# Reordering the fill of a software-pipelined cross-attention and gated feed-forward kernel: query stores ahead of key transfers, a second low-part buffer, a second bank for the maxima, and gating weights in column blocks

### What does this kernel compute?

```python
def _L0_xattn_ref(q, k, v, Wc, bc):
    # qh: b, group, head, s, d;  kh = vh: b, group, t, d
    scores = jnp.einsum('bghsd,bgtd->bghst', qh, kh) * scale      # scale = 32 ** -0.5
    probs = jax.nn.softmax(scores, axis=-1)
    out = jnp.einsum('bghst,bgtd->bghsd', probs, vh)
    out = out.transpose(0, 3, 1, 2, 4).reshape(b, s, D_MODEL)
    return out @ Wc.T + bc

def _L0_ffn_ref(x, w_gating, w_linear):      # _qdot: both operands to E4M3, result in BF16
    ff_gate = _qdot(x, w_gating[0])          # 512 -> 2048
    gate_value = jax.nn.gelu(ff_gate)
    ff1 = _qdot(x, w_gating[1])              # 512 -> 2048
    return _qdot(gate_value * ff1, w_linear) # 2048 -> 512

x = x + _L0_xattn_ref(_layernorm(x), ctx_512, ctx_512, Wc, bc)
x = x + _L0_ffn_ref(_layernorm(x), w_gating, w_linear)
```

### What was edited?

In the fill, the DMA queue's program now issues the stores of the step's queries first, then the spreading of its keys, then the way back of the queries, and the load of the keys two batches ahead last; the output layer's weights and bias are loaded one step later, the second context load two steps later. The low part of the queries has two buffers and two semaphores in place of one. The scores for the maxima alternate between banks 5 and 1 in place of bank 5 alone, and their matmuls and reductions stand at other places among a step's work. The gating weights are cut in eight column blocks of 256 hidden columns of both matrices (the host lays them out so), each with its own semaphore, loaded one step later than the row blocks were; the first quad's `up` blocks wait for the block that they read. The split of the output layer's weights stands one step later on ScalarE and VectorE, and the bias is added two steps later. In the periods only one thing moves: for i of 0 and 1 the transpose of the maxima of batch a + i + 1 stands behind `down(f + i, 0)` on TensorE, and not ahead of it.

```diff
     RING = 6
     XS = 3
+    WB = 8
     EXPS = "natural_log_exp_and_others"
     GELU = "gelu_apprx_tanh_and_others"
...
-        wg8 = sb("wg8", [P, 2, KC, HID], FP8)
+        wg8 = sb("wg8", [P, WB, 2, KC, HID // WB], FP8)
         wl8 = sb("wl8", [P, MC, D], FP8)
         wcT_hi = sb("wcT_hi", [P, J, D], F32R)
...
         xn = sb("xn", [P, D], F32)
         xT_hi = [sb(f"xT_hi{i}", [P, D], F32R) for i in range(R)]
-        xT_lo = sb("xT_lo", [P, D], F32R)
+        xT_lo = [sb(f"xT_lo{i}", [P, D], F32R) for i in range(2)]
         kraw = [sb(f"kraw{i}", [KR, G * S], F32) for i in range(2)]
         kT = [sb(f"kT{i}", [P, G * S], F32R) for i in range(R)]
...
         c_pool, c_dve, wc_in, bc_in, wct_hi, wct_lo = map(sem, (
             "c_pool", "c_dve", "wc_in", "bc_in", "wct_hi", "wct_lo"))
-        wg_in, wl_in = sem("wg_in"), sem("wl_in")
+        wg_in = [sem(f"wg_in{i}") for i in range(WB)]
+        wl_in = sem("wl_in")
         x_in = [[sem(f"x_in{i}_{k}") for k in range(R)] for i in range(XS)]
         ctx_ld = [sem(f"ctx_ld{i}") for i in range(2)]
...
         qlo_in = [sem(f"qlo_in{i}") for i in range(R)]
         qhi_out = [sem(f"qhi_out{i}") for i in range(R)]
-        qlo_out = sem("qlo_out")
+        qlo_out = [sem(f"qlo_out{i}") for i in range(2)]
         khi_done, klo_done = map(sem, ("khi_done", "klo_done"))
         kraw_in = [sem(f"kraw_in{i}") for i in range(2)]
...
                 if s >= R:
                     sp.wait_ge(sc_done, G * (s - R) + G)
-                sp.dma_start(lo_scratch[s % R], xT_lo[:].bitcast(F32)).then_inc(qlo_out, 16)
+                sp.dma_start(lo_scratch[s % R], xT_lo[s % 2][:].bitcast(F32)).then_inc(qlo_out[s % 2], 16)
             def queries_hi_back(s):
...
             def queries_lo_back(s):
-                sp.wait_ge(qlo_out, 16 * (s + 1))
+                sp.wait_ge(qlo_out[s % 2], 16 * (s // 2 + 1))
                 sp.dma_start(qT[s % R][HD:2 * HD].rearrange("d j g t -> d j (g t)").bitcast(F32),
                              lo_scratch[s % R].rearrange("(j d) c -> d j c", j=J)).then_inc(qlo_in[s % R], 16)
...
                 if j < R:
                     load_x(R + j)
+                if filled(j):
+                    queries_hi(j)
+                    queries_lo(j)
+                    keys_spread(j)
+                    queries_hi_back(j)
+                    queries_lo_back(j)
                 if j < FILL:
                     load_keys(j + 2)
-                if filled(j):
-                    keys_spread(j)
-                    queries_hi(j)
-                    queries_lo(j)
-                    queries_hi_back(j)
-                    queries_lo_back(j)
-                if j == 0:
+                if j == 1:
                     sp.dma_start(wc_f32, wc_t_in.rearrange("p (j n) -> p j n", j=J)).then_inc(wc_in, 16)
                     sp.dma_start(bc_rows[:], bc.rearrange("(a n) -> a n", a=1).broadcast_to([P, D])).then_inc(bc_in, 16)
-                if j == 0:
+                if j == 2:
                     load_ctx(1)
                 if filled(j - 1):
...
             def load_gating(k):
-                mat, c = k // KC, k % KC
-                pool.dma_start(wg8[:, mat, c, :], w_gating[mat, c * P:(c + 1) * P, :]).then_inc(wg_in, 16)
+                pool.dma_start(wg8[:, k].rearrange("p a c n -> p (a c n)"), w_gating[k]).then_inc(wg_in[k], 16)
             def load_linear(c):
...
             rstd_first(1)
             for j in range(STEPS):
-                if filled(j - 1):
-                    load_gating(j - 1)
+                if filled(j - 2):
+                    load_gating(j - 2)
                 if first_quad(j - 4):
                     rstd_second(j - 4)
                 if filled(j + 2):
                     rstd_first(j + 2)
-                if filled(j):
-                    bias(j)
                 if filled(j - 3) and j - 3 < 6:
                     attn_low(j - 3)
+                if filled(j - 2):
+                    bias(j - 2)
                 if j == FILL + 1:
                     attn_low(6)
...
                 if filled(j - 3):
                     reciprocal(j - 3)
-                if j == 2:
-                    for c in range(J):
-                        weights_hi(c)
                 if filled(j - 2):
                     exp(j - 2, 0)
                     exp(j - 2, 1)
+                if j == 3:
+                    for c in range(J):
+                        weights_hi(c)
                 if filled(j - 3) and j - 3 < 6:
                     attn_high(j - 3)
...
                     pe.wait_ge(qhi_done, s + 1)
                 if filled(s):
-                    b = bank[5]
-                    if g >= 1:
-                        pe.wait_ge(max_done, G * s + g)
-                    elif s >= 1:
+                    b = bank[1] if g % 2 else bank[5]
+                    if g >= 2:
+                        pe.wait_ge(max_done, G * s + g - 1)
+                    elif g == 0 and s >= 1:
                         pe.wait_ge(nT_done, s)
+                    elif g == 1 and s >= 1:
+                        pe.wait_ge(max_done, G * s)
+                        if s >= 5:
+                            pe.wait_ge(xqT_done, s - 4)
                 elif i < 2:
                     b = max_bank
...
                 if s >= 1:
                     pe.wait_ge(attn_done, s)
-                if s == 0:
-                    pe.wait_ge(wct_lo, J)
                 if s % R == 0 and s >= FILL:
                     pe.wait_ge(max_done, G * s + 2 * G)
...
                 if m == 0:
                     pe.wait_ge(xqT_done, R * (q + 1))
-                    if q == 0:
-                        pe.wait_ge(wg_in, 16 * 2 * KC)
+                if q == 0 and m % 2 == 0:
+                    pe.wait_ge(wg_in[m // 2], 16)
                 if m == 0 and q == 0:
                     pe.wait_ge(qlo_done, FILL)
...
                     pe.wait_ge(gelu_done, t - 1)
                 for c in range(KC):
-                    mm = nc.tensor.matmul(g_bank[m % 2][:], wg8[:, 0, c, m * P:(m + 1) * P], xqT[q % 2][:, c, :],
+                    mm = nc.tensor.matmul(g_bank[m % 2][:], wg8[:, m // 2, 0, c, m % 2 * P:(m % 2 + 1) * P], xqT[q % 2][:, c, :],
                                           start=(c == 0), stop=(c == KC - 1))
                 mm.then_inc(upg_done, 1)
...
                     pe.wait_ge(act_done, t - 1)
                 for c in range(KC):
-                    mm = nc.tensor.matmul(f_bank[m % 2][:], wg8[:, 1, c, m * P:(m + 1) * P], xqT[q % 2][:, c, :],
+                    mm = nc.tensor.matmul(f_bank[m % 2][:], wg8[:, m // 2, 1, c, m % 2 * P:(m % 2 + 1) * P], xqT[q % 2][:, c, :],
                                           start=(c == 0), stop=(c == KC - 1))
                 mm.then_inc(upf_done, 1)
...
                 if j == 2:
                     pe.wait_ge(c_dve, 3)
+                if filled(j - 1):
+                    scores_for_max(j - 1, 1)
                 if filled(j - 3):
                     values(j - 3)
-                if filled(j - 1):
-                    scores_for_max(j - 1, 1)
+                if first_quad(j - 4):
+                    projection(j - 4, 0)
+                if filled(j - 1):
+                    scores_for_max(j - 1, 2)
                 if filled(j - 2):
                     scores(j - 2, 0)
                     scores(j - 2, 1)
                 if first_quad(j - 4):
-                    projection(j - 4, 0)
-                if filled(j - 1):
-                    scores_for_max(j - 1, 2)
+                    projection(j - 4, 1)
+                if filled(j - 1):
+                    scores_for_max(j - 1, 3)
                 if filled(j - 2):
                     scores(j - 2, 2)
-                if first_quad(j - 4):
-                    projection(j - 4, 1)
-                if filled(j - 1):
-                    scores_for_max(j - 1, 3)
                 if first_quad(j - 4):
                     projection(j - 4, 2)
...
                         scores(a + i, 0)
                         scores(a + i, 1)
-                        if i < 2:
-                            maxima_turned(a + i + 1)
                     if quad(n):
                         down(f + i, 0)
                     if quad(n + 2):
-                        if i == 2:
-                            maxima_turned(a + 3)
+                        if i < 3:
+                            maxima_turned(a + i + 1)
                         if i < 2:
                             scores_for_max(a + i + 2, 0)
...
             def queries_lo(s):
                 dve.wait_ge(qhi_done, s + 1)
-                if s >= 1:
-                    dve.wait_ge(qlo_out, 16 * s)
-                nc.vector.tensor_tensor(xT_lo[:], q_bank_of(s)[:], xT_hi[s % R][:].bitcast(F32),
+                if s >= 2:
+                    dve.wait_ge(qlo_out[s % 2], 16 * (s // 2))
+                nc.vector.tensor_tensor(xT_lo[s % 2][:], q_bank_of(s)[:], xT_hi[s % R][:].bitcast(F32),
```

(35 more changed lines are left out.)

### What did one profiled run look like?

How to read it: one execution, slowest core, us unless ns; L and a number is a source line. 1 busy time by engine, 2 the same in 40 slices (tenths; PEclk the granted TensorE clock), 3 DMA queues, 4 the chain that set the end, 5 groups by cost and what they waited for, 6 DMA issues and landing times.

```text
span 1240.0 us, 18518 instructions
## 1 busy us (share of the span) xinstructions
PE 1175.9 (95%) x5875; PEld 594.1 (48%) x5952; DVE 859.2 (69%) x1418; ACT 608.3 (49%) x1058; POOL 289.7 (23%) x405
## 2 busy tenths in 40 slices
PE   2576999999999999999999999999999999999998
PEld 1253554545455454545545454554545455454543
DVE  4675777767677776767777676777767677775532
ACT  1343556464645646464564545446454544645332
POOL 3233223222222322222232222223222222321100
PEclk9987999999999999999999999999999999999999
DMA  7977834525353452625345262534525353350000
GB/s 214 188 162 148 165 112 133 158 90 177 89 165 113 131 159 90 184 81 167 111 132 159 91 179 87 164 114 129 161 91 179 87 163 114 114 168 35 1 35 34
DMA packets 100160, 157.22 MB, mean 127 GB/s; under 512 B 15840, under 2 KB 27104, under 8 KB 99936
## 3 DMA queue, kind: packets, MB, share of 16 engines
q1 hardware_dynamic: 96800, 152.89, 41.3%
q0 software_dynamic: 3264, 3.15, 3.2%
HBM read 97.78 MB, written 50.33 MB: 119 GB/s over the span
## 4 chain that ended last, share of the span: by engine, by line
PE 91%; DMA 3%; issue 2%; DVE 2%; SPq 1%; ACT 0%; POOL 0%; DVEq 0%
PE bank L672 18%; PE bank L648 17%; PE bank L656 17%; PE bank L620 14%; PE bank L583 6%; PE bank L562 5%; PE bank L597 5%; PE bank L601 4%; PE bank L527 2%; DMA lo_scratch<-xT_lo 1%; PE bank L632 1%; PE bank L570 1%; DVE negmax L802 1%; DMA qT<-negmaxT 1%; SPq L212 1%
## 5 line engine op out<-in xcount | busy, mean ns | idle before, releaser
L802 DVE TENSOR_REDUCE negmax<-bank 128x4 f32<-128x512 f32 x256 | 174.1, 690 | 137.6 <-PE bank L562 137.2
L444 ACT ACTIVATE gate<-bank 128x512 bf16<-128x512 f32 x256 | 151.9, 593 | 239.1 <-PE bank L648 235.9
L648 PE MATMUL bank<-xqT,wg 128*128 128x512 bf16 x990 | 257.1, 381 | 1.8
L656 PE MATMUL bank<-xqT,wg 128*128 128x512 bf16 x981 | 255.9, 379 | 1.7 <-DVE act_raw L852 0.2
L672 PE MATMUL bank<-wl,act_raw 128*128 128x512 fp8e4 x1024 | 250.3, 381 | 0.0
L410 ACT ACTIVATE probs<-bank 128x512 f32<-128x512 f32 x256 | 138.7, 591 | 145.1 <-PE bank L583 145.0
L852 DVE TENSOR_TENSOR act_raw<-bank,gate 128x512 fp8e4<-128x512 f32 x256 | 174.5, 683 | 36.0 <-PE bank L656 28.8
L562 PE MATMUL bank<-kbd,xT_hi 128*128 128x512 f32 x256 | 136.1, 532 | 23.0 <-DMA kbd<-kT 13.0
L656 PEld LDWEIGHTS bank<-xqT,wg 128*128 128x128 fp8e4 x1024 | 99.0, 98 | 122.6 <-DVE act_raw L852 5.0
L320 POOL TENSOR_TENSOR attn_lo<-attn,attn_hi 128x512 fp32r<-128x512 f32 x64 | 82.7, 1292 | 307.2 <-ACT attn_hi L424 307.2
L672 PEld LDWEIGHTS bank<-wl,act_raw 128*128 128x128 fp8e4 x1024 | 87.9, 98 | 117.2 <-issue 31.8
(11 more groups left out here) (54 smaller groups left out, 1368.9 us busy)
## 6 DMA issues: line engine op xcount, KB each, us to landing
qT<-hi_scratch SPq DMA_DIRECT2D x128, 256.0 KB, 3.8
x_t<-in_x SPq DMA_DIRECT2D x64, 256.0 KB, 3.0
kbd<-kT SPq DMA_DIRECT2D x256, 64.0 KB, 3.1
hi_scratch<-xT_hi SPq DMA_DIRECT2D x64, 256.0 KB, 2.0
lo_scratch<-xT_lo SPq DMA_DIRECT2D x64, 256.0 KB, 2.5
qT<-lo_scratch SPq DMA_DIRECT2D x64, 256.0 KB, 3.3
out<-out_t SPq DMA_DIRECT2D x64, 256.0 KB, 2.0
kraw<-in_ctx_turned SPq DMA_DIRECT2D x192, 64.0 KB, 2.4
```

The costliest lines, as they stand in the source:

```text
L444: nc.scalar.activation(gate[t % 2][:], g_bank[t % 2][:], ACT.Gelu_apprx_tanh).then_inc(gelu_done, 1)
L648: mm = nc.tensor.matmul(g_bank[m % 2][:], wg8[:, 0, c, m * P:(m + 1) * P], xqT[q % 2][:, c, :], start=(c == 0), stop=(c == KC - 1))
L656: mm = nc.tensor.matmul(f_bank[m % 2][:], wg8[:, 1, c, m * P:(m + 1) * P], xqT[q % 2][:, c, :], start=(c == 0), stop=(c == KC - 1))
L802: nc.vector.tensor_reduce(negmax[s % 2][:].rearrange("p (j g) -> p g j", j=J)[:, g, :], b[:].rearrange("p (j t) -> p j t", j=J), AX.X, ALU ...
```

### How fast was the old version?

| | before |
|---|---|
| median of 3 runs | 1238.6 us (1237.37 to 1243.53) |
| profiled execution, its own time / span in the trace | 1242.09 us / 1240.0 us |
| mean granted TensorE clock, share of full | 0.988 |
| PE (TensorE matmuls) busy | 1175.9 us (95%) |
| DVE (VectorE) busy | 859.2 us (69%) |
| ACT (ScalarE) busy | 608.3 us (49%) |
| POOL (GpSimd) busy | 289.7 us (23%) |
| DMA queue of SyncE, share of 16 engines' span | 41.3% |

### What was predicted before the run?

The prediction took TensorE to bound the kernel nearly everywhere, with room only in the fill. Its sum was 9 us for store landings plus 4 for the maxima, less 1 for later keys: 12 us, giving 1226 us, from 1216 to 1237.

### Did it help?

Change in run time: -0.75%.

| | before | after |
|---|---|---|
| median of six runs | 1240.04 us (1237.37 to 1243.53) | 1230.78 us (1226.65 to 1232.84) |
| profiled execution, own time / span | 1242.09 / 1240.0 us | 1229.52 / 1227.7 us |
| PE busy | 1175.9 us | 1175.5 us |
| first `up` matmul starts | 125.78 us | 113.37 us |
| from there to the end of the span | 1114.2 us | 1114.3 us |

The ratio is 0.9925, with a 95% interval of 0.9912 to 0.9939: 9.3 us less. The two profiled executions lie further apart, 12.3 us, and all of that lies ahead of the first `up`; the periods take the same time to 0.1 us.

A forecast was written before the change was run, and what follows sets the result against it.

The forecast's parts named there:

- the query stores that land earlier: Fill: second low buffer and new order take the low queries' store off the path, about 3 us a landing, 9 us.
- the second bank: Fill: takes most of TensorE's 9.3 us of waits for the maxima, of which 4 us count on the path.
- keys that come later: Fill: the keys' spread, now behind the stores, makes TensorE's waits (13.0 us) grow; 1 us is taken off the gain.
- half of a landing: Fill: about half of each low store's landing (5.87 and 6.66 us) counts, about 3 us, over three pairs of steps.
- only the fill has room: TensorE binds nearly everywhere else; in the first four slices (124 us) 50 to 62 us of it are idle.
- the move in the periods is worth nothing: Periods: moving the transpose of the maxima gains nothing where TensorE doesn't wait, 0.2 us in all between 260 and 1150 us.
- feared loss by the later transposes: Periods: late maxima's row holds scores, 28 turns in 14 periods lose 0.75 us each, 21 us, giving 1248 us; slower 0.06.
- How the stores held the fill: Fill: with one buffer the next step's subtraction waits for the low queries' store behind the keys' transfers, 5.87 and 6.66 us.
- one block lands behind the fill: Gating weights at the fill's end: one block or two, at 3.3 us a block, now lands behind the fill.
- DMA as what stays: Fill: DMA stays busy 93 to 105 us of the 124, no byte less is moved, so at most some 20 us can be had.

### Why was the prediction right?

The forecast was 1226 us from 1216 to 1237, that is 12 us faster; 9.3 us were measured. The sum was 9 us for the query stores that land earlier, 4 for the second bank, less 1 for keys that come later. The first term came out, the other two didn't, so that the sum came near is in part luck.

**The main cause: the order in which the DMA queue's program issues a fill step's transfers.** With that order alone changed (stores of the queries first, then the spread of the keys, the load of later keys last) the kernel took 1230.56 us against 1239.14, ratio 0.9926 (0.9911 to 0.9941); the whole change has 0.9925 (0.9912 to 0.9939). The forecast had 9 us for this term, measured are 8.6 us with the order alone, 11.1 us with the second low buffer beside it. Its size is luck in part too: it counts half of a landing, over three pairs of steps, where the chain of waits shows two such landings and no row gives the half.

**That only the fill has room, and that the move in the periods is worth nothing: right.** From the first `up` to the end the two profiles have 1114.2 and 1114.3 us. The feared loss by the later transposes, 0.75 us each (a price that no row gave), isn't there.

**How the stores held the fill: half right.** The forecast read from the chain of waits that the store of the low queries lands late behind the keys, and that the one low buffer then holds the next step's subtraction. The late landing is what the new order cured; the buffer didn't have to be doubled for it. With the one buffer kept and the order changed, VectorE's wait for it fell from 16.6 to 4.6 us (in an execution of 1226.83 us, the shortest of six). The second buffer adds 2.4 us by the medians (1228.17 against 1230.56), with overlapping intervals (0.9891 to 0.9924 and 0.9911 to 0.9941), so its worth isn't settled. The forecast didn't see the second thing that the late landing did. The DMA queue's program issues in order, and stood 31.7 us in the fill before the way back until the high store had landed; the maxima's row, 8 KB, was sent behind that, 3.4 us after it was ready in the step looked at, and TensorE waited 3.16 us before the scores that need it, which started at 74.10 us, when it had landed (about 73.9). With the order alone that wait of the program fell to 10.8 us and TensorE's waits of this kind from 11.9 to 4.6 us. VectorE's wait by itself doesn't measure the gain: with the second bank and the new order of work alone VectorE's wait for the buffer was 19.1 us and the kernel still 5.3 us faster. Both effects, the late row and the late subtraction, went together in every run with the new order; which share of the 8.6 us each has was not tried apart, nor were the stores' place and the keys' load.

The Trainium skill ("DMA: Bandwidth & Descriptors", section "Issuing engines are not separate DMA queues") says that starting DMAs from several engines saves only the sequencer's time to start them, usually small. No run here issued the maxima from another engine; what the trace shows is the program's waiting, not its time to start them: it stood 31.7 us of the fill waiting for the high stores to land, and the transfers behind in its order stood with it.

**The keys that come later, 1 us: the cost lay elsewhere.** The forecast let TensorE's waits for the spread keys (13.0 us) grow, as they stand behind the stores now. They fell, to 6.8 us with the order alone and to 3.8 us in the whole change. What came onto the chain of waits is the load of the raw keys two batches ahead, now issued last: 8.16 and 7.18 us with the order alone, 4.23 and 6.03 us in the whole change. What that costs was not tried apart.

**The second bank, 4 us: right alone, wrong in the sum. This is the step that failed.** Alone, the second bank with the new order of work on TensorE and VectorE (together "the banks" from here on) made the kernel 5.3 us faster (0.9961, 0.9948 to 0.9974). On top of the rest it gave nothing and rather cost: the whole change without the banks took 1226.89 us, ratio 0.9898 (0.9881 to 0.9915), against 0.9925 (0.9912 to 0.9939), intervals that just touch, so by the ends of the intervals the banks are worth at most 0.4 us there. The forecast added the two gains; the runs show that they don't add up, and that both act on the same steps of the fill is the likely reason. In the whole change the wait left the maxima's matmuls (9.3 to 1.4 us) for the transpose of the maxima (2.1 to 10.5 us) and for the input of the feed-forward part, which is turned in the same bank 1 (7.0 us, new). TensorE's granted clock from 45 to 113 us was 0.76 there and 0.85 without the banks, between its two levels of 1.2 and 2.4 GHz. The timeline of the whole change shows a place where it falls:

```profile
67.28 0.28 PE L575 MATMUL bank<-ident_f,negmax 128*16 128x128 f32 x1 [2.08 <-DVE negmax L803]
68.34 0.61 PE L635 MATMUL bank<-ident_b,xqb 128*128 128x128 bf16 x4 [0.79 <-ACT xqb L431]
68.75 1.06 PE L528 MATMUL bank<-ident_f,xn 128*128 128x128 f32 x4
...
72.58 0.77 PE L567 MATMUL bank<-kbd,xT_hi 128*128 128x512 f32 x1 [2.35 <-ACT xqT L438]
73.28 1.94 PE L600 MATMUL bank<-probs,ones_f 128*32 128x512 f32 x8
```

Behind waits of 2.08 and 0.79 us the four transposes at 68.75 us take 1.06 us, where those of the step before took 0.61 us. So the clock is down already when the wait of 2.35 us comes, and the eight matmuls behind it take 1.94 us. With the queue order and second buffer alone they took 1.07 us, and no wait is shown ahead of them there:

```profile
76.67 1.07 PE L597 MATMUL bank<-probs,ones_f 128*32 128x512 f32 x8
```

Whether the clock costs the 3.3 us isn't shown, and the cause of this loss stays open. The two profiled executions with these clocks are equally long (1227.7 us, and 1227.8 us without the banks), and TensorE's waits from 45 to 113 us are much the same (17.4 and 18.5 us), so the lines don't say where the 3.3 us between the medians go. Over all executions clock and time go together: the mean granted clock was 0.985 or 0.986 in five of the six of the whole change (1229.52 to 1232.84 us) and 0.992 in the sixth (1226.65 us), and 0.992 or 0.993 in all four without the banks (1225.87 to 1230.4 us). No run held the clock fixed. The Trainium skill ("TensorE: Matmul & The Clock Gate", section "Loop structure matters more than you think") says that matmuls after a long wait for a transfer run cold, that is at the lower clock. The waits shown here are for VectorE and ScalarE, so these lines don't show that rule.

**The weights.** The output layer's weights one step later cost 3.3 us alone (1.0026, 1.0011 to 1.0040), which the forecast had not counted. The whole without the banks has this move in it too and was the fastest kernel measured, so what it costs alone doesn't tell what it costs in the whole. The column blocks of the gating weights, with the later transpose, are worth some 2 us by the medians, which isn't clear of noise: without them the ratio is 0.9944 (0.9922 to 0.9966), with them 0.9925 (0.9912 to 0.9939). As forecast one block lands behind the fill: it was issued at 110.65 us and took 9.7 us to land, while the first `up` starts at 113.37 us.

**DMA as what stays: not tested.** Its busy time up to the first `up` went from 98 us (45 us at 0.80 and 80.5 us at 0.77) to 93 us (45 us at 0.90 and 68.1 us at 0.77), so nearly the same transfers, some 22 MB by the views' GB/s, were done in 12.4 us less. No run lowered the bytes.

### What carries over to other kernels?

Read the waits of the queue's own program, not only those of the compute engines: where it stands for a landing, everything behind it in its order is late, here an 8 KB row that TensorE needed. Put the transfers whose landing the same program waits for ahead of bulk ones, and what isn't wanted for two steps last; that alone was worth as much as the whole of this change. Look at the chain of waits again afterwards: the load put last stood on it then, with 8.16 and 7.18 us. Don't add up gains of parts that work on the same steps: 11.1 us and 5.3 us came together with others to 9.3 us, and the part that was good alone gave nothing in the whole.

### What did the runs show of the hardware that was not expected?

Nearly the same number of matmuls of the fill kept TensorE busy for different times, by the order of work and the banks: 226 matmuls from 45 to 113 us were busy 53.1 us at a mean granted clock of 0.76, and 227 matmuls 49.5 us at 0.85. The stores of 256 KB landed in 5.5 us (high) and 5.4 us (low; medians of the fill's eight) in the kernel before, issued behind four key transfers, and in 2.9 and 3.0 us in the changed one, issued ahead of them. The high store issued at 24.85 us in the changed kernel, behind the 1 MB of output weights, still took 7.9 us. A row of 8 KB took 1.8 to 7.7 us to land in the fill of the kernel before.
